# Column maxima of two batches shared by two engines, and expert weights brought in later, in an attention and mixture-of-experts kernel

**Profiler page.** One profiled execution on the slowest core, in us unless ns is written; L12 is line 12 of the kernel. 1 busy time (PEld: TensorE's weight loads), 2 busy tenths in 40 slices (PEclk: granted clock), 3 DMA queues, 4 the chain that ended last, 5 costly groups with the idle time before them and its releaser, 6 DMA issues. The chain is left out here.

```text
span 1121.0 us, 34178 instructions
## 1 busy us (share of the span) xinstructions
PE 1016.1 (91%) x14962; PEld 678.5 (61%) x14962; DVE 693.5 (62%) x1282; ACT 481.0 (43%) x788; POOL 339.2 (30%) x233
## 2 busy tenths in 40 slices
PE   3757978899999989999999989999999989999998
PEld 2216743676557755776557755776557855777555
DVE  4891649564876388664876388664885468602632
ACT  2105720573227622574227622574317622475322
POOL 4410600061323323161323323161332423101544
PEclk9558985898999999999999999999999989999999
DMA  5950431043511454043511354043521455002232
GB/s 120 277 162 28 153 97 56 13 153 112 145 49 55 145 149 131 22 153 111 146 51 54 132 161 133 22 153 106 142 58 52 135 141 148 16 3 79 86 104 67
DMA packets 89187, 115.51 MB, mean 103 GB/s; under 512 B 22320, under 2 KB 67504, under 8 KB 84528
## 3 DMA queue, kind: packets, MB, share of 16 engines
q1 hardware_dynamic: 89040, 113.33, 34.5%
HBM read 78.04 MB, written 35.26 MB: 101 GB/s over the span
## 5 line engine op out<-in xcount | busy, mean ns | idle before, releaser
L629 ACT ACTIVATE probs<-ps 128x512 f32<-128x512 f32 x512 | 291.4, 603 | 158.0 <-PE ps L1186 104.9
L861 DVE TENSOR_REDUCE col_max<-ps 128x2 bf16<-128x1024 f32 x256 | 302.8, 1226 | 63.5 <-PE ps L1158 62.4
L531 POOL TENSOR_TENSOR probs<-probs,spread 128x512 f32<-128x512 f32 x128 | 164.2, 1283 | 448.8 <-DVE probs L878 422.5
L1186 PE MATMUL ps<-qrel,rel 128*128 128x32 bf16 x5120 | 210.2, 194 | 0.0
L647 ACT ACTIVATE probs<-ps 128x512 f32<-128x512 f32 x136 | 81.3, 598 | 295.4 <-PE ps L1248 295.2
L1186 PEld LDWEIGHTS ps<-qrel,rel 128*128 128x128 bf16 x5120 | 180.5, 101 | 0.0
L1269 PE MATMUL ps<-probs,wd 128*128 128x512 f32 x272 | 140.3, 604 | 2.5 <-POOL probs L531 2.5
L1179 PE MATMUL ps<-qst,kst 128*128 128x64 bf16 x2560 | 129.5, 194 | 10.4 <-DMA qst<-max_rows_by_slot 5.3
L1199 PE MATMUL ps<-probs,v_ones 128*32 128x256 f32 x2048 | 133.8, 384 | 0.0
L1139 PE MATMUL ps<-k_pc,content_op 64*128 64x384 bf16 (+2 forms) x512 | 82.3, 340 | 54.9 <-DVE col_max L861 37.7
L878 DVE TENSOR_TENSOR probs<-ps,probs 128x512 f32<-128x512 f32 x136 | 93.1, 684 | 55.7 <-PE ps L1248 42.2
(11 more groups left out here) (158 smaller groups left out, 1193.8 us busy)
## 6 DMA issues: line engine op xcount, KB each, us to landing
spread<-combine_rows SPq DMA_DIRECT2D x256, 128.0 KB, 3.2
qrel<-q_rows SPq DMA_DIRECT2D x32, 384.0 KB
qst<-q_rows SPq DMA_DIRECT2D x16, 384.0 KB
kst<-k_rows SPq DMA_DIRECT2D x16, 384.0 KB
kst_far<-k_rows SPq DMA_DIRECT2D x16, 384.0 KB
q_rows<-q_pc SPq DMA_DIRECT2D x8, 384.0 KB, 2.9
k_rows<-k_pc SPq DMA_DIRECT2D x8, 384.0 KB, 2.4
q_rows<-q_even SPq DMA_DIRECT2D x8, 384.0 KB, 3.2
```

Source lines behind the costliest of these rows:

```text
L531: pool.tensor_tensor(inner[:, n % NINNER, :], gated[:, n % NGATED, :], spread[:, n % NSPREAD, :], ALU.mult).then_inc(inner_done, 1)
L629: act.activation(probs[:, u % 2, :, q0:q0 + QG], bank[n % NT].rearrange("p (h q) -> p h q", q=QG), ACT.Exp, scale=SCORE_SCALE).then_inc(ex ...
L861: dve.tensor_reduce(col_max[:, u // (NL // 2), :, u % (NL // 2)], ps[:, pair:pair + 2, :], AX_X, ALU.max).then_inc(group_maxima, 1)
L1186: last = pe.matmul(by_query[:, :, j:j + 2], rel[:, t0:t0 + P], qrel[:, :, q0:q0 + 2], start=False, stop=(j == QG - 2), skip_group_check=True)
```

**Starting point.**

| what | before |
|---|---|
| median of 3 runs | 1115.83 us (1114.87 to 1119.52) |
| the profiled execution's own time, and its span | 1122.84 us, 1121.0 us |
| TensorE, VectorE, ScalarE, GpSimd busy | 1016.1, 693.5, 481.0, 339.2 us |
| mean granted TensorE clock | 0.94 of full speed |
| bytes moved, mean rate | 115.51 MB, 103 GB/s |

**Reference program.**

```python
h = layernorm(x) * (1 + ca) + sa
q, k, v = proj(Wq), proj(Wk), proj(Wv)                    # of h
scores = (q . k + q . rel_emb[clip(i - j, -128, 128) + 128]) / sqrt(8)
local = softmax(scores) @ v
sigma = elu(q) + 1
glob = (sigma @ M) / (sigma @ z + 1e-6)
x = x + ga * ((gate * local + (1 - gate) * glob) @ Wo.T + bo)
h = layernorm(x) * (1 + cb) + sb
combine = weights of the 8 experts chosen, from sigmoid(h @ gate_w.T), else 0
routed = sum over e of (silu(h @ w_gate[e].T) * (h @ w_up[e].T) * combine[e]) @ w_down[e]
x = x + gb * (routed + shared_expert(h))
```

**Modification.** For batches 0 and 1 the lead scores go through three pairs of banks instead of two. Of each three rounds among the first 30, two are copied by ScalarE as bfloat16 into the space of `spread`, where VectorE reduces both by two maxima steps of halves and two short reductions; it reduces the other rounds from the banks as before. VectorE sets all of `qst` to zero at the start in place of four loads of zeros. The expert weights come in after the first maxima, into `spread` and `x_keep`; ScalarE rounds the gate weights behind tile 11 and the up weights behind tile 59 of the first attention, and GpSimd takes the low parts. Beside these: the first lead copy goes ahead of the bias of k, the cast of `rel_lead` goes to ScalarE, the stores are counted in two groups so that the first stacks can be loaded ahead of the query copies, the table is cut between the maxima, and the steps of the first `after_attend` stand further apart.

```diff
+SHARED = 2
+TREES = 10
+def shared(b):
+    return b < SHARED
+def by_act(u):
+    return u < 3 * TREES and u % 3 > 0
+def pair_of(b, u):
+    return 2 * (u % 3) if shared(b) else 2 * (u % NPAIR)
...
+        lead_copies = spread[:].rearrange("p a q -> p (a q)").bitcast(BF16).rearrange("p (g r k) -> p g r k", g=2, k=S)
...
-            fills += [(qst[own_slot, 1 - s].rearrange("p a q -> p (a q)").bitcast(F32), a["zeros"]),
-                      (qst[rows, s].rearrange("p a q -> p (a q)").bitcast(F32), a["zeros"][0:SLOT - MROW])]
...
-        expert_loads = [(wg32, a["wg"]), (wu32, a["wu"]), (wd[:], a["wd"])]
+        expert_loads = [(stage, a["wg"][:, 0:BLK, :]), (last_gate, a["wg"][:, BLK, :]), (last_up, a["wu"][:, BLK, :]),
+                        (wd[:], a["wd"])]
...
+        FIRST_AT = dict(comb=5, attn=11, attn_turn=17, residual=17, norm=23, h2=29, route=35)
+        TURN_EARLY = 20
+        EXPERTS_AT = (11, 59)
+        TABLE_AT = (17, 20, 23, 26)
...
             def store_pieces(b, first=False):
...
                 if first:
                     lead_trip(b)
-                    load(fills, fills_in)
-                    load(expert_loads, experts_in)
...
+                else:
+                    load(fills, fills_in)
+                if first:
+                    sp.wait_ge(pieces_stored, ONE + 16 * N_STORES)
...
+                    for s in range(2):
+                        load_stack(s, qst[:, s], q_dram[0], s)
+                        load_stack(s, kst[:], k_dram[0], s)
...
                 load_x(b + 1)
+                if b == 0:
+                    load(expert_loads, experts_in)
                 store_pieces(b + 1)
+                if b == 0:
+                    sp.wait_ge(experts_lo, 1)
+                    load([(stage, a["wu"][:, 0:BLK, :])], up_in)
...
-            pool.wait_ge(experts_hi, 1)
-            pool.tensor_tensor(wg_lo[:], wg32, wg_hi[:], ALU.subtract).then_inc(consts_ready, 1)
...
                 first_norm(b + 1)
+                if b == 0:
+                    pool.wait_ge(experts_hi, 1)
+                    pool.tensor_tensor(wg_lo[:, BLK, :], last_gate, wg_hi[:, BLK, :], ALU.subtract)
+                    pool.tensor_tensor(wu_lo[:, BLK, :], last_up, wu_hi[:, BLK, :], ALU.subtract)
+                    pool.tensor_tensor(wg_lo[:, 0:BLK, :], stage, wg_hi[:, 0:BLK, :], ALU.subtract).then_inc(experts_lo, 1)
...
+            def lead_copy(b, u):
...
+                if group >= 2:
+                    act.wait_ge(group_maxima, NL * ((group - 2) // TREES) + 3 * ((group - 2) % TREES) + 4)
+                act.wait_ge(scores_a, ONE + NL * b + u + 1)
+                pair, row = pair_of(b, u), 2 * (u % 3 - 1)
+                act.copy(lead_copies[:, (u // 3) % 2, row:row + 2, :], ps[:, pair:pair + 2, :]).then_inc(max_copied, 1)
...
+                    if b == 0 and n == EXPERTS_AT[0]:
+                        act.wait_ge(experts_in, 16 * len(expert_loads))
+                        act.copy(wg_hi[:, BLK, :], last_gate)
+                        act.copy(wu_hi[:, BLK, :], last_up)
+                        act.copy(wg_hi[:, 0:BLK, :], stage).then_inc(experts_hi, 1)
+                    if b == 0 and n == EXPERTS_AT[1]:
+                        act.wait_ge(up_in, 16)
+                        act.copy(wu_hi[:, 0:BLK, :], stage).then_inc(experts_hi, 1)
...
+            dve.memset(qst[:].rearrange("p s a q -> p (s a q)").bitcast(F32), 0.0).then_inc(vec_set, 1)
...
             def lead_maxima(b, u):
+                if shared(b) and by_act(u):
+                    return
...
+                if shared(b) and 3 <= u <= 3 * TREES:
+                    copied_maxima(b, u // 3 - 1)
+
+            def copied_maxima(b, i):
...
+                dve.wait_ge(max_copied, 2 * (TREES * b + i + 1))
+                dve.tensor_tensor(rows[:, :, 0:S // 2], rows[:, :, 0:S // 2], rows[:, :, S // 2:S],
+                                  ALU.max).then_inc(tree_chain, 1)
+                dve.wait_ge(tree_chain, link + 1)
+                dve.tensor_tensor(rows[:, :, 0:S // 4], rows[:, :, 0:S // 4], rows[:, :, S // 4:S // 2],
+                                  ALU.max).then_inc(tree_chain, 1)
+                dve.wait_ge(tree_chain, link + 2)
+                for v in range(2):
+                    u = 3 * i + 1 + v
+                    dve.tensor_reduce(col_max[:, u // (NL // 2), :, u % (NL // 2)], rows[:, 2 * v:2 * v + 2, 0:S // 4], AX_X,
+                                      ALU.max).then_inc(group_maxima, 1)
...
+                    elif shared(b):
+                        if u >= 3 and by_act(u - 3):
+                            pe.wait_ge(max_copied, 2 * (TREES * b + (u - 3) // 3) + u % 3)
+                            pe.nop(nofuse=True)
+                        elif u >= 3:
+                            pe.wait_ge(group_maxima, NL * b + max(u - 4, 1))
+                            pe.nop(nofuse=True)
...
-                if u == NL // 2 + 1:
+                if u == TURN_EARLY:
                     pe.wait_ge(linear_halves, ONE + 2)
                     turn_col_max(0, 0)
             turn_col_max(0, 1)
...
-            pe.wait_ge(experts_in, 16 * len(expert_loads))
             attend(0, True)
             after_attend(0, False, True)
+            pe.wait_ge(experts_lo, 2)
+            pe.wait_ge(experts_in, 16 * len(expert_loads))
```

More of the change, by code:

```diff
@@ L205, in build @@
         rel_piece = wmod[:, 0:TW // 2].bitcast(BF16)
-        wg32, wu32 = (spare[:, 3 * TW + n * (BLK + 1) * P:3 * TW + (n + 1) * (BLK + 1) * P].rearrange(
-            "p (n i) -> p n i", i=P) for n in range(2))
+        stage = spread[:].rearrange("p a q -> p (a q)").rearrange("p (n i) -> p n i", i=P)
+        last_gate, last_up = x_keep[:, 0, :], x_keep[:, 1, :]
         ps = ctx.enter_context(nc.psum_tensor("ps", [P, 8, 512], F32))
@@ L222, in build @@
         fills_in = sem("fills_in")
+        experts_lo, up_in, max_copied, tree_chain = sem("experts_lo"), sem("up_in"), sem("max_copied"), sem("tree_chain")
         pool_set, vec_set, masks_ready, rel_lead_ready = (
@@ L289, in build @@
         ]
-        expert_loads = [(wg32, a["wg"]), (wu32, a["wu"]), (wd[:], a["wd"])]
+        expert_loads = [(stage, a["wg"][:, 0:BLK, :]), (last_gate, a["wg"][:, BLK, :]), (last_up, a["wu"][:, BLK, :]),
+                        (wd[:], a["wd"])]
         RUNS = [(0, 3, 0, 0), (3, 2, 1, 0), (5, 1, 2, 0)]
         N_STACK = 10
-        N_STORES = 5 * len(RUNS)
+        N_STORES = 2 * len(RUNS)
+        N_COPIES = 3 * len(RUNS)
         N_OPS = 4
@@ L319, in build, with at, max_bank @@
         VALUES = {3: (0, 1), 7: (2, 3)}
-        POOL_SETS, VEC_SETS = 3, 3
+        POOL_SETS, VEC_SETS = 3, 4
         FIRST_MAXIMA = (8, 16)
         LINEAR_AT = 12
+        TURN_EARLY = 20
+        EXPERTS_AT = (11, 59)
+        TABLE_AT = (17, 20, 23, 26)
+        def at(b, steps, name):
+            return steps[name] if b > 0 or name == "comb" else FIRST_AT[name]
+        def max_bank(b, half):
+            return 7 if b == 1 and half == 0 else MAX_BANK[half]
         block = ctx.enter_context(nc.Block())
@@ L340, in load_for_output, with store_rows @@
                 sp.dma_start(x_res, a["x"][bass.ds(b, 1)].rearrange("o (n p) d -> p (o n) d", p=P)).then_inc(res_in, 16)
-            def store_rows(to, pieces, of_keys):
+            def store_rows(to, pieces, of_keys, done):
                 for r, n, pq, pk in RUNS:
                     rows = pieces[:, pk:pk + n, :] if of_keys else pieces[:, pq:pq + 1, :].broadcast_to([P, n, S])
-                    sp.dma_start(to[r:r + n].rearrange("r p q -> p r q"), rows).then_inc(pieces_stored, 16)
+                    sp.dma_start(to[r:r + n].rearrange("r p q -> p r q"), rows).then_inc(done, 16)
             def lead_trip(b):
@@ L352, in lead_trip, with load_stack @@
                              lead_dram.rearrange("i (r a) j -> r i (a j)", a=HP)).then_inc(lead_in, 16)
+            def load_stack(s, to, source, half):
+                sp.dma_start(to[SLOT * s:SLOT * s + MROW].rearrange("p a q -> p (a q)"),
+                             source.rearrange("r (s d a) q -> s d r (a q)", s=2, d=HD)[half]).then_inc(stacks_in, 16)
             def store_pieces(b, first=False):
@@ L361, in store_pieces, with load_stacks @@
                     lead_trip(b)
-                    load(fills, fills_in)
-                    load(expert_loads, experts_in)
                 sp.wait_ge(q_pieces_done, b + 1)
-                store_rows(q_dram[0], q_pc[:], False)
+                store_rows(q_dram[0], q_pc[:], False, pieces_stored)
                 sp.wait_ge(k_pieces_done, b + 1)
-                store_rows(k_dram[0], k_pc[:], True)
+                store_rows(k_dram[0], k_pc[:], True, pieces_stored)
                 if not first:
                     lead_trip(b)
+                else:
+                    load(fills, fills_in)
+                if first:
+                    sp.wait_ge(pieces_stored, ONE + 16 * N_STORES)
```

(120 more changed lines are left out.)

25 lines of the change are left out of this document (10 added, 15 removed).

**Estimate beforehand.** Bounds: the first maxima phase, where transfers end last, closely followed by VectorE, and the second phase with 32 VectorE maxima. Terms 14 + 4 - 4 = 14 us saved, so 1102 us, range 1093 to 1111.

**Effect.** Run time went down by 1.4%.

| | before | after |
|---|---|---|
| median (lowest to highest), same chip | 1117.67 us (1114.87 to 1122.61) | 1103.44 us (1101.58 to 1105.35) |
| ratio, 95% interval | | 0.9864 (0.9839 to 0.9888) |
| profiled execution's own time; its span | 1122.84 us; 1121.0 us | 1101.58 us; 1099.8 us |

The account below looks back on a forecast made before the run.

Parts of the forecast that it names:

- 14 in the first phase: First maxima phase and its transfers, up to attention 0: it should begin near 77 us, 14 us saved.
- 4 in the second: Second maxima phase, 156.6 to 202 us: only about 4 us saved, as TensorE becomes the next bound.
- 4 given back: Attention 0 pays back about 4 us: ScalarE waits for the experts' transfer, makes 4 us of casts; three score banks cover TensorE.
- 5 us for GpSimd's subtractions: First phase: removing GpSimd's subtractions, beside which a tiny VectorE scaling took 3.75 us, saves some 5 us in all.
- 6 for the trees: VectorE, each maxima phase: a tree saves 0.6 us on two direct maxima, 6 us a phase.
- 2 for an earlier start: Start of the first phase: the operands start some 2 us sooner.
- A tree for two copied rounds: VectorE, per pair: 1.8 us if its first step costs about what the 0.69 us cast of the same size does.
- The strongest way to slower: First tree step 1.28 us, trees lose 4 us a phase, ScalarE's wait stalls TensorE by 12: 1124 us; slower 0.04.
- the next bound: Second phase: TensorE, already busy for 36.49 of 45.40 us at clock 0.58, limits the saving to about 4 us.

**Why the prediction was right, and where it was not.**

The main cause of the measured gain of 15.2 us is that VectorE, which bounds both maxima phases once the transfers are out of the way, has less to do in them: 20 of 32 rounds of each are copied by ScalarE, and VectorE takes two of them in a tree of 1.86 us where two direct maxima took 2.44. With the sharing alone taken out, and all the rest of the change left, 3.8 us of the gain remained. The moved transfers are its condition: with zeros and experts loaded early again and the sharing left, 4.7 us remained. In the traces attention 0 begins at 77.00 us instead of 91.34, the stretch between attention 0 and attention 1 takes 43.88 us instead of 52.56, and attention 0 itself gives back 4.9. The forecast of 1102 us met 1103.44, and its sum (14 in the first phase, 4 in the second, 4 given back) was right in kind; one term was half its true size, and steps inside another were wrong without showing in its total.

Together the two halves gain more than 3.8 and 4.7 added up. Without the sharing attention 0 began at 81.29 us, which is 10.1 of the 14.3 us, but 5.8 went back in attention 0, where the experts now arrive. Without the moved transfers the sharing shortened the second phase by 6.1 us, but attention 0 began at 93.83 us, behind a wait of 5.99 us for a transfer and 2.5 us later than before: the sharing can bring it forward only where transfers do not end last. The 1.3 MB of zeros alone, put back as loads, moved the start from 77.00 to 84.40 us while VectorE ended where it had. What the smaller parts of the change bring (the stores in two groups, the cast on ScalarE, the steps further apart) no run separates.

The first phase, 14 us and attention 0 near 77 us, came out right, in part by luck. The terms named for it on VectorE's chain, 5 us for GpSimd's subtractions, 6 for the trees and 2 for an earlier start, make 13; taken from the turn of VectorE's last maxima, at 85.81 us before, they lead to 73 and not to 77, and the forecast does not say where the difference lies. In the trace that turn came at 76.77, 9.0 us sooner. The two small scalings beside GpSimd's old subtractions fell from 2.11 and 3.75 us to 0.24 each, 5.4 us in all. The trees brought 4.4 us of the 6: VectorE was busy for 43.52 us in that phase, and for 47.94 without the sharing. The first of them ran beside GpSimd and took 3.29 us. And the first lead score came 0.9 us later, not 2 sooner. Had VectorE been done at 73, the transfers would have ended last, near 75.5 us by the estimate from the run with the zeros.

A tree for two copied rounds was put at 1.8 us and took 1.86, against two direct maxima of 1.22. The strongest way to slower, a first tree step of 1.28 us, did not come: it took 0.68. (The terms listed for that way, 5.3 us saved at the start of attention 0, 4 lost in the second phase and 12 in attention 0, make 1126.5 us and not 1124.) The Trainium skill, "VectorE: DVE Perf Modes", section "The perf-mode tier table", states that a two-tensor operation on bfloat16 in SBUF runs at twice the rate of float32; the trace agrees, with 1024 bfloat16 elements in 0.68 us and 512 float32 elements in 0.69.

The step that an earlier start of the operands would bring the first lead score 2 us sooner failed: it came at 27.55 us, 0.87 later than before. GpSimd did start sooner, at 16.25 us instead of 18.16, but beside VectorE's splits of q and k, some of whose steps took 2.00 and 2.27 us instead of 0.43 and 0.69, and the score then waited for the last piece of k. With GpSimd's start moved back, the steps of q were short again, those of k were stretched in their place, and the first score came at 27.77 us. The Trainium skill, "SBUF — State Buffer", section "Who interferes with whom", states that VectorE and GpSimd share a pair of ports that one of them holds for a whole instruction; the trace agrees, the stretched steps being about as long as GpSimd's 1.9 to 2.3 us ones, and maxima read from the banks still took 1.23 us.

The second phase was mis-sized: 4 us forecast, 8.7 in the traces. The step that failed is that TensorE, busy for 36.49 of 45.40 us at clock 0.58, would become the next bound and take 2 of the 6 us that the trees save; that row itself left 8.9 us of room. VectorE bounded the stretch before and after: it was busy for 38.63 us instead of 44.69, which is the 6.1 us of the trees, and stood idle for 5.25 us instead of 7.87, the other 2.6. TensorE did not stay at its clock: with three pairs of banks it ran up to three rounds on end and waited for VectorE 7 times in place of 16 (6.1 us, before 7.1), and over the stretch the granted clock was 0.85 instead of 0.61, between the levels of 1.2 and 2.4 GHz; its 296 matmuls kept it busy for 28.36 us instead of 39.55. In four other runs with the sharing the clock was 0.70 to 0.89 and the stretch took 43.9 to 46.5 us, so the gain is 6 to 9 us; even at 0.70, where TensorE was busy for 33.96 us, VectorE's 6.1 us came through whole. With the sharing off the stretch took 52.76 us at 0.60. What raised the clock was not isolated: in the run at 0.70 TensorE waited only 3 times. Nor was the third pair of banks run without the trees, so that the 2.6 us cannot be put down to it.

The 4 us given back in attention 0 were 4.9. Rounding five tiles later, when the weights had landed, brought 2.1 us of them back in the trace; 2.8 stay with the late experts, 4.4 us of ScalarE's casts in the stream of exponentials among them.

**What to carry to other kernels.**

Where a stage ends on the later of a transfer chain and an engine's chain, price both ends before a change and cut both, and add what the moved work costs where it goes: either half alone gained 4 to 5 us here, the two 15, because the sharing could not move an end set by transfers, and most of what the moved transfers gained went back in attention 0. Add up the terms of each chain to its own end: here they led to 73 us, not to the 77 that was forecast and met. Before work is started sooner on GpSimd, look at what VectorE does in that moment: here its casts and subtractions beside GpSimd took 1.8 to 2.3 us instead of 0.4 to 0.7 whether GpSimd began at 16.25 or at 18.24 us. TensorE's busy time at a low granted clock is no bound yet: read in other rows what the same matmuls cost at the higher level before calling it the next limit.

**What the runs showed that was not expected.**

- Four loads of zeros, 1.3 MB, cost 7.4 us at the start of attention 0; setting all of that tile on VectorE took 3.47 us, at a point where it had stood for 3.96 us before the change, waiting for its first input.
- Splits on VectorE took 1.8 to 2.3 us instead of 0.4 to 0.7 each beside GpSimd, and starting GpSimd 2 us later changed the first score by only 0.2 us.
- The time of one steady batch is 126 to 129 us in the same trace, at clocks of 1.00 and 0.97: a difference of 2 to 3 us between two single profiles can come from there alone.
